# Softmax attention on one core: row maxima prepared 26 tiles ahead instead of 24, a step order that alternates, and 16 groups written out instead of looped

## What was changed

`AHEAD` goes from 24 to 26, so a group keeps 6 maxima of its own. The step becomes `SMVSMVSMSVM`: S and M alternate, where two S stood side by side before. Y and X go behind the second M of steps 2 and 6. The pieces of `AFTER` are spread over three steps instead of two; `take_out` moves behind the exponential of the fourth S, `high` from behind the second S of step 2 or 6 to behind the first S of step 3 or 7. And the loop is gone: all 16 groups are written out, with constant wait values and without the extra semaphores.

```
-        AHEAD = 24
+        AHEAD = 26
-        STEP = "SMVSMVSSMVM"
+        STEP = "SMVSMVSMSVM"
...
                 if kind == "S":
                     out.append(("S", GH * step + i))
+                elif kind == "M":
+                    m = GH * step + i
+                    out.append(("N", AHEAD + m) if m < OWN else ("M", m - OWN))
                     if i == 1 and step == TURN_OWN:
                         out.append(("Y", 1))
                     if i == 1 and step == TURN_NEXT:
                         out.append(("X", 0))
-                elif kind == "M":
-                    m = GH * step + i
-                    out.append(("N", AHEAD + m) if m < OWN else ("M", m - OWN))
...
-            LOOPED = (GROUPS - 2) // NB * NB
-            body(0, 0, 0, True, True)
-            with eng.Fori(0, LOOPED // NB) as u:
-                for t in range(1, NB + 1):
-                    body(NB * u + t, u + t // NB, t % NB, False, True)
-            for t in range(LOOPED + 1, GROUPS):
-                body(t, t // NB, t % NB, False, t < GROUPS - 1)
+            for t in range(GROUPS):
+                body(t, t // NB, t % NB, t == 0, t < GROUPS - 1)
...
-                hold(sp, xt_copied, 2 * t + x + 1, sp_passed)
+                sp.wait_ge(xt_copied, 2 * t + x + 1)
...
-                hold(act, o_stored[hf], 32 * (t + 1), act_passed)
+                act.wait_ge(o_stored[hf], 32 * (t + 1))
...
-                        if (s, h) == (KP, 2):
+                        if (s, h) == (KP, 3):
                             take_out(0, t)
-                        if (s, h) == (0, 2) and not first:
+                        if (s, h) == (0, 3) and not first:
                             take_out(1, t - 1)
-                        if (s, h) == (KP + 2, 1):
+                        if (s, h) == (KP + 3, 0):
                             high(0, t)
-                        if (s, h) == (2, 1) and not first:
+                        if (s, h) == (3, 0) and not first:
                             high(1, t - 1)
...
-            AFTER = {(1, 0): sums_out, (1, 1): invert, (1, 2): normalize, (2, 3): low}
+            AFTER = {(1, 0): sums_out, (2, 0): invert, (2, 2): normalize, (3, 2): low}
```

More of the change, by code:

```diff
@@ L501, in stage_attend @@
         pv_done, o_summed, o_taken, sums_taken = sem("pv_done"), sem("o_summed"), sem("o_taken"), sem("sums_taken")
-        sp_passed, act_passed = sem("sp_passed"), sem("act_passed")
         some_ready, rec_ready = sem("reciprocal_ready"), sem("reciprocal_rows_ready")
@@ L539, in stage_attend @@
         FROM = -len(PREPARE) % RING
-        assert len(RINGED) % RING == 0 and OWN % GH == 0 and OWN // GH <= TURN_OWN
+        assert len(RINGED) % RING == 0 and OWN <= GH * TURN_OWN and OWN + MU // 2 <= GH * TURN_NEXT
         def head_and_tile(i):
@@ L561, in load @@
             def load(t, buf):
-                if not (isinstance(t, int) and t < 2):
-                    hold(sp, scores_done, SU * t, sp_passed)
-                if isinstance(t, int) and t == 0:
+                if t >= 2:
+                    sp.wait_ge(scores_done, SU * t)
+                if t == 0:
                     sp.sem_inc(loaded[0], 16 * STACK_LOADS)
@@ L568, in load @@
                     load_stacks(sp, d, k, qs[buf], ks[buf], t, loaded[buf])
-                if not (isinstance(t, int) and t < 2):
-                    hold(sp, pv_done, STEPS * (t - 1) + 2, sp_passed)
+                if t >= 2:
+                    sp.wait_ge(pv_done, STEPS * (t - 1) + 2)
                 sp.dma_start(v[buf][:], d["V"][t]).then_inc(loaded[buf], 16)
             def max_rows(t, buf, x):
-                hold(sp, xt_copied, 2 * t + x + 1, sp_passed)
+                sp.wait_ge(xt_copied, 2 * t + x + 1)
                 cols = slice(x * HALF, (x + 1) * HALF)
@@ L580, in body @@
             def body(t, u, buf, first, prepare):
-                if not isinstance(t, int) or t + 2 < GROUPS:
+                if t + 2 < GROUPS:
                     load(t + 2, (buf + 2) % NB)
@@ L590, in store @@
             def store(t, hf):
-                hold(sp, ol_ready, 2 * t + hf + 1, sp_passed)
+                sp.wait_ge(ol_ready, 2 * t + hf + 1)
                 cols = slice(hf * HALF, (hf + 1) * HALF)
@@ L747, in high @@
                 n = 2 * t + hf
-                bias = k.bv[:, t:t + 1] if isinstance(t, int) else k.bv[:, bass.ds(t, 1)]
+                bias = k.bv[:, t:t + 1]
                 act.wait_ge(on_ready, n + 2)
-                hold(act, o_stored[hf], 32 * (t + 1), act_passed)
+                act.wait_ge(o_stored[hf], 32 * (t + 1))
                 nc.scalar.activation(oh[:, hf], on[:], ACT.Identity, bias=bias).then_inc(oh_ready, 1)
```

## The program it belongs to

```
x = x + tanh(g_xattn) * xattn(layernorm(x), ctx, mask)
x = x + tanh(g_ffn)   * ffn(layernorm(x))        # linears quantized to 8 bits
# inside xattn, for each of 64 (batch, head) pairs:
scores = Q K^T / sqrt(32);  scores = where(mask == 0, -1e9, scores)
ctx    = softmax(scores, axis=-1) V              # then the output projection
```

## The kernel as it stood

| | us |
|---|---|
| median of 3 runs | 1659.69 |
| lowest and highest run | 1655.22 and 1660.45 |
| profiled execution, its own time | 1657.17 |
| span of the profiled execution, first to last instruction | 1655.4 |
| TensorE busy in the span | 1423.1 (86%) |
| VectorE busy | 1313.9 (79%) |
| GpSimd busy | 932.0 (56%) |
| ScalarE busy | 865.7 (52%) |

### Profiler output for the unedited kernel

How to read it: one execution, slowest core, us unless ns; L and a number is a source line. 1 busy time by engine, 2 the same in 40 slices (tenths; PEclk the granted TensorE clock), 3 DMA queues, 4 the chain that set the end, 5 groups by cost and what they waited for, 6 DMA issues and landing times. The chain is left out here.

```text
span 1655.4 us, 36545 instructions
## 1 busy us (share of the span) xinstructions
PE 1423.1 (86%) x14598; PEld 576.1 (35%) x14598; DVE 1313.9 (79%) x1337; ACT 865.7 (52%) x932; POOL 932.0 (56%) x693
## 2 busy tenths in 40 slices
PE   4899999569999899989998999999978938993998
PEld 1344444223333333333333333333323414441433
DVE  7777776488888788878887788888826997999786
ACT  3233223136666566656665666666661347872553
POOL 7131111057777677777777677777773749920011
PEclk9899999789999999999999999999998968996999
DMA  8565563832033303321331233030006805562886
GB/s 280 143 217 187 165 217 125 221 104 61 28 82 78 68 25 84 76 54 41 84 74 42 54 84 75 21 75 21 11 24 229 304 26 204 242 259 109 289 297 227
DMA packets 126917, 207.07 MB, mean 125 GB/s; under 512 B 11956, under 2 KB 65204, under 8 KB 125248
## 3 DMA queue, kind: packets, MB, share of 16 engines
q1 hardware_dynamic: 119616, 187.73, 36.6%
q0 software_dynamic: 3424, 8.95, 1.7%
q10 hardware_dynamic: 3744, 8.39, 1.4%
HBM read 124.29 MB, written 72.35 MB: 119 GB/s over the span
## 5 line engine op out<-in xcount | busy, mean ns | idle before, releaser
L724 POOL TENSOR_TENSOR x<-x 128x512 f32<-128x512 f32 x512 | 670.0, 1321 | 220.3 <-ACT x L765 213.3
L792 DVE TENSOR_REDUCE row_max<-ring 128x1 f32<-128x1024 f32 x512 | 617.1, 1219 | 153.1 <-PE ring L626 146.7
L765 ACT ACTIVATE x<-ring 128x1024 f32<-128x1024 f32 x512 | 514.7, 1027 | 317.2 <-PE ring L688 317.2
L650 PE MATMUL o_acc<-x,v 128*32 128x512 f32 x2048 | 265.9, 596 | 3.0 <-ACT x L765 3.0
L626 PE MATMUL ring<-ffn_w_int 128*32 128x512 f16 x2560 | 194.9, 381 | 13.4 <-DVE row_max L792 13.2
L688 PE MATMUL ring<-ffn_w_int 128*32 128x512 f16 x2560 | 181.5, 382 | 22.7 <-issue 10.5
L626 PE MATMUL ring<-x 128*32 128x512 f16 x1536 | 118.9, 392 | 31.9 <-DMA v<-scratch_V 16.8
L659 PE MATMUL sum_acc<-x,ones 128*32 128x512 f32 x1024 | 132.1, 592 | 0.6 <-POOL x L724 0.6
L1361 PE MATMUL down<-ffn_w_int,hq 128*128 128x512 bf16 x512 | 114.8, 385 | 14.9 <-ACT hq L1347 14.9
L1152 PE MATMUL hid<-xqT,ffn_w_int 128*128 128x512 bf16 x512 | 119.1, 389 | 8.7 <-ACT xqT L1182 7.6
L688 PEld LDWEIGHTS ring<-ffn_w_int 128*32 128x32 f16 x2560 | 60.2, 96 | 179.4 <-issue 70.9
(11 more groups left out here) (181 smaller groups left out, 2079.0 us busy)
## 6 DMA issues: line engine op xcount, KB each, us to landing
scratch_G<-gelu SPq DMA_DIRECT2D x56, 512.0 KB, 2.6
g_in<-scratch_G SPq DMA_DIRECT2D x28, 1024.0 KB, 6.1
x<-in_ctxT SPq DMA_DIRECT2D x8, 1024.0 KB, 7.1
x<-in_x SPq DMA_DIRECT2D x8, 1024.0 KB, 8.8
scratch_V<-x SPq DMA_DIRECT2D x32, 256.0 KB, 3.1
v<-scratch_V SPq DMA_DIRECT2D x16, 512.0 KB, 5.7
out<-x POOLq DMA_DIRECT2D x7, 1024.0 KB, 7.4
ffn_w_int<-scratch_QH SPq DMA_DIRECT2D x20, 256.0 KB, 4.0
```

What stands on the lines that cost most here:

```text
L650: last = nc.tensor.matmul(oacc[h * DK:(h + 1) * DK], v[buf][:, kt, h * DK:(h + 1) * DK], prob[:, s % 2, h, part], tile_position=(0, h * DK ...
L724: nc.gpsimd.tensor_tensor(pair[:, s % 2, h], prob[:, s % 2, h, 0], prob[:, s % 2, h, 1], ALU.add).then_inc(pair_done, 1)
L765: nc.scalar.activation(prob[:, s % 2, h], ring[slot][:], ACT.Exp, scale=SM_SCALE).then_inc(exp_done, 1)
L792: nc.vector.tensor_reduce(mraw[:, i:i + 1], ring[slot][:], AX.XY, ALU.max).then_inc(max_done, 1)
```

## A guess before measuring

TensorE bounds the kernel, mostly waiting for VectorE's queue. 1657.2 - 14.4 (loop) - 56 (order) - 3 - 2 (groups 0, 15) + 2.3 (preparation) = 1584.1 us profiled; with 2.5 to the median, 1586, range 1562 to 1614.

## On the chip

Faster: a run takes 4.7% less time than it did.

The changed kernel takes **1579.56 us** (median of 4 runs, 1578.46 to 1583.41), the kernel before 1657.78 in the same series. The ratio is 0.9531, with a 95% interval from 0.9514 to 0.9548: 4.7% faster. 1586 was forecast, within 1562 to 1614. The profiled execution takes 1579.47 us.

A forecast was written before the change was run, and what follows sets the result against it.

The forecast's parts named there:

- The loop: Back edges of the group loop: without taken branches, 3.65 us less in three windows and 1.75 in two, 14.4 us.
- The order: Attention groups 1 to 14: the new order takes each from 54.8 to 50.8 us, 56 us less in all.
- Step by step: Steps of a half group, waits included: 6.46 (0, 4), 6.13 (1, 5), 6.80 (2, 6), 6.02 us (3, 7).
- Groups 0 and 15: First and last attention groups: estimated 3 and 2 us less, from the same prices.
- GpSimd's share: VectorE's scaling, `normalize` and `low` depend on GpSimd's additions; let start 0.2 us before the running addition ends.
- The 0.28 of the earlier trace rows: VectorE's scaled maxima: 0.28 us taken as their time alone, 1.17 beside a GpSimd addition.
- the rival of whole additions: `low` and `normalize` start only at the addition's end, 0.2 us later each: 8 us more, 1594; chance 0.12.
- the preparation gets two more chained maxima: 2.3 us more: Preparation, ahead of the attention groups: two more chained maxima on VectorE add 2.3 us.
- The 2.5 us added from the profile to the median: Whole kernel: the median of the runs was taken as 2.5 us above the profiled execution.
- only the loop counts: Rival, attention stage: only the loop's removal gains, waits move elsewhere in the ring: 1645 us; chance 0.08.
- Code in a straight line: Rival, instruction fetch: TensorE waits at each of 110 packets; 0.66 us eats the gain, 1 us gives 1696; chance 0.03.
- All waits: Rival, TensorE in groups 1 to 14: every wait vanishes, 48.6 us a group, 32 us less: 1554; chance 0.10.

The follow-up runs named there:

- e1: Kernel before with only the loop removed, all 16 groups written out; 1638.76 us, ratio 0.9905 to the kernel before.
- e2: Kernel before with the whole new order (26 ahead, alternating step, endings spread), loop kept; 1597.30 us, ratio 0.9655 to the kernel before.
- e6: Changed kernel with GpSimd adding only 64 of the 512 columns of each pair of probabilities; 1567.10 us, ratio 0.9474 to the kernel before.
- e3: Changed kernel with 24 maxima ahead instead of 26; 1585.30 us, ratio 0.9583 to the kernel before.
- e5: Changed kernel with `invert`, `normalize` and `low` one maximum later and `high` one exponential later; 1569.52 us, ratio 0.9483 to the kernel before.
- e9: Changed kernel with the old step order, two S side by side; 1617.33 us, ratio 0.9772 to the kernel before.
- e10: Kernel of e5 with GpSimd's two long output-bias additions held until the preparation's first scaled maxima are ready; 1565.08 us, ratio 0.9443 to the kernel before.
- e4: Changed kernel with `low` behind the fourth maximum of steps 3 and 7 instead of the third; 1576.08 us, ratio 0.9525 to the kernel before.

## Afterwards

### Why the prediction was right

**The loop.** 14.4 us were forecast, e1 shows 14.6. The gap belongs to the taken branch: with the branch it stays in e2, without it it is gone in e1. e1 takes the register waits out too, but the place speaks for the branch: the first starts at 568.3 and takes some 4.3 us, and the next matmul stands at 572.91.

**The order.** 56 us were forecast in groups 1 to 14. The difference of 54.80 and 50.91 in 14 groups is 54.5. Step by step: 6.46, 6.13, 6.80 and 6.02 us were worked out, 6.51, 6.10, 6.81 and 6.03 measured. Groups 0 and 15 were estimated at 3 and 2 us less; from first to next first exponential, and to the end of the last one, they lost 3.2 and 2.5 (51.6 to 48.4, 44.0 to 41.5). No steps were worked out for these two, so that they came out so close is partly luck.

**GpSimd's share.** `low` was worked out at 1.34 (5.66 to 7.00) and takes 1.36. The scaling was to end at about 4.8 in its step and ends at 4.82 (at 766.57, and the step's first S stands at 761.75). Two of its sizes were too large, and they cancel, since one was worked out from the other. The 0.28 of the earlier trace rows was not a lone time. An addition was still running, until 366.22:

```profile
363.70 2.52 POOL L724 TENSOR_TENSOR x<-x 128x512 f32<-128x512 f32 x2 [0.44 <-ACT x L765]
```

The lone scaling takes 0.20 (e6). And it gets on later than 0.2 us ahead of the addition's end. These are the additions that the scaling and `low` above meet, after:

```profile
765.24 1.28 POOL L718 TENSOR_TENSOR x<-x 128x512 f32<-128x512 f32 x1 [0.39 <-ACT x L759]
```

```profile
754.42 1.28 POOL L718 TENSOR_TENSOR x<-x 128x512 f32<-128x512 f32 x1 [0.45 <-ACT x L759]
```

They end at 766.52 and 755.70. Less the lone times of e6, the scaling starts to work at 766.37, 0.15 us before, and `low` at 755.51, 0.2 before. In all meetings of this trace it is about 0.14 for the scaling, 0.13 for `normalize` and 0.2 for `low`. So the rival of whole additions falls, by so much a meeting; that GpSimd's additions lengthen the three operations, e6 shows. The Trainium skill (SBUF — State Buffer, "SBUF: two separate sides") has the lock held for the full instruction: the trace agrees that it is held, and has it end those 0.13 to 0.2 us early by the record. The profile calls GpSimd's spans rough, so whether the lock ends early or the record late is not shown.

**The term of the sum that was mis-sized** is "the preparation gets two more chained maxima: 2.3 us more". The two tiles did cost 2.4 (e3 against the changed kernel), but the preparation became 0.7 us shorter between the two profiles, 32.2 to 31.5. The sum had been made against a profile whose first scaling took 3.36 us; the row stood in the trace of before (3355 ns at 340.0 us), and the sum carried it on. With the stage also beginning 2.1 us earlier (first maximum at 319.6 instead of 321.75), and 0.7 gone behind it, the profiles differ by 77.7 where 73.1 were forecast. The 2.5 us added from the profile to the median came from three runs; with the fourth it is 0.6 before, and it is 0.1 after. So the sum came out 4.6 too high and this term 2.4. (The stage itself lost 74.2 us of the 75.4 forecast for it.)

**The rivals.** That only the loop counts falls by e2. Code in a straight line slows nothing: e1's written-out groups take 54.8 like looped ones. Nor is there more code to bring. The two instruction queues moved 110 and 23 packets of 1.80 and 0.19 MB before, and after (packets, MB, share of 16 engines):

```profile
q8 instruction: 105, 1.72, 0.5%
q14 instruction: 32, 0.26, 0.0%
```

All waits did not vanish: M2 of steps 2 and 6 and S1 of steps 4 and 0 wait, where the steps worked out said so, and e5 takes both away.

### What to carry to other kernels

When a full engine shares a ring of buffers with slower consumers, walk one step with starts and lengths from the trace, the ring rule, and the other engines' phases; here it gave the four steps of the change to 0.05 us before it ran, and the half of each later variant to 0.4. Small operations on the consumer's queue cost what the next unit waits for, so spread them one for each gap, and change the unit order with them: either alone gave some 23 of 59.6 us. Before calling a time lone, look at the other engine's rows beside it. Check whether the profile that a sum starts from holds an accident of its own.

### What the runs showed of the hardware

The first scaling, 128x16 numbers, has two lengths. In the profiles of the kernel before, e6 and e9 it takes 3.4 to 3.5 us, in those of the other eight kernels 0.2 to 0.5. The rows of e6 show VectorE's scaling meeting the second of GpSimd's two long additions (337.62 + 4.49 = 342.11, the scaling ends at 342.17); those of e5 show it ready shortly before the first one's end (335.68 + 4.50 = 340.18, it ends at 340.23), and so getting in between the two.

```profile
338.74 3.43 DVE L792 TENSOR_SCALAR minus_max_cols<-row_max 128x16 f16<-128x16 f32 x1
```

```profile
337.62 4.49 POOL L866 TENSOR_TENSOR ctxT_lo<-ctxT_lo,bo_rows 128x2048 f32<-128x2048 f32 x1
```

```profile
339.75 0.48 DVE L792 TENSOR_SCALAR minus_max_cols<-row_max 128x16 f16<-128x16 f32 x1
```

```profile
335.68 4.50 POOL L866 TENSOR_TENSOR ctxT_hi<-ctxT_hi,bo_rows 128x2048 f32<-128x2048 f32 x1 [78.58 <-DMA ctxT_hi<-in_x]
```

So 3 us of the time hang on the arrival: the scaling stands 0.2 to 0.4 us ahead of the second long addition's start in the profiles with a short one (e10 apart, which holds the additions back), and 1.1 to 1.2 behind it in the three with a long one. How much of the scatter of the runs this explains was not measured.

One addition is not the most that an operation of VectorE can lose. At the end of group 15 GpSimd adds without a break, and in e4 `low` waited there through five whole additions; in e10 it took 4.89 us in the same place, and in e5 1.24, having got in behind the first. What decides it stays open. The time of the stage does not hang on it: in e4 VectorE then idles 0.64 us until TensorE is done.

```profile
1146.21 6.83 DVE L819 SCALAR_TENSOR_TENSOR o_lo<-o_norm,bv_cols,o_hi 128x512 f16<-128x512 f32 x1 [9.70 <-ACT o_hi L745]
```

```profile
1118.93 33.56 POOL L718 TENSOR_TENSOR x<-x 128x512 f32<-128x512 f32 x26 [0.44 <-ACT x L759]
```

The taken branch is not one price: 4.29 us in the kernel before and 3.42 in e2 (medians). After two of the three edges before, the window of the group behind shows a clock of 0.97, in e2 the group that holds the last edge (814.81 to 869.33) shows 0.99, the one behind it 0.98, and the other looped groups 1.00. What decides it stays open.
